# Edge slots of a graph layer sorted with the values as weights, and turned back by one more matmul

## The edit

The operands of the 18 sorting matmuls change places: `vals` (50 columns) is loaded as weights and `ohr` (128 columns) moves, so the sum is 50 by 128 instead of 128 by 50. ScalarE copies that sum to a new bf16 tile `turned_s` (`keep_slots`), one more matmul against the identity turns it back (`turn_slots`), and `store_slots` copies it to `routed` as before. On TensorE the sorting goes from the front of a step to its end, `kvyz` is cut into `kv` and `qyz` with the turn between them; ScalarE's `kv_act` is cut likewise. On VectorE `values` is done one step later, in the same place of the step's order, and `hot_block` waits for it.

```diff
--- before.py
+++ after.py
@@ -329,6 +329,7 @@
         pb("behind_attention", [128, BEHIND])
         oht = pb("oht", [128, RING + TAIL, 2, 128], BF16)
         ohs = pb("ohs", [128, RING + TAIL, 2, 256], BF16)
+        turned_s = pb("turned_s", [2 * NI, 2, 128], BF16)
         phase.close()
 
 
@@ -347,7 +348,7 @@
         s_e, p_ix, v_sub, v_oh, pe_e, v_agg = (sem(n) for n in (
             "s_e", "p_ix", "v_sub", "v_oh", "pe_e", "v_agg"))
         g_in = [sem(f"g_in{k}") for k in range(UN)]
-        p_ve, a_kp = sem("p_ve"), sem("a_kp")
+        p_ve, a_kp, pe_tt, a_tt = sem("p_ve"), sem("a_kp"), sem("pe_tt"), sem("a_tt")
         s_rt, s_ew, f_st, f_ag, f_mean, f_rs, f_xf, f_tr, f_xt, f_lg, f_lb = (sem(n) for n in (
             "s_rt", "s_ew", "f_st", "f_ag", "f_mean", "f_rs", "f_xf", "f_tr", "f_xt", "f_lg", "f_lb"))
         z_out, f_top, f_oe, pe_rank, f_pg, f_up, f_slot, p_eid, v_tok = (sem(n) for n in (
@@ -667,9 +668,15 @@
         def _(act):
             def store_slots(g, par):
 
+                act.wait_ge(pe_tt, g + 1)
+                act.copy(routed[:, :, :, bass.ds(g, 1)].rearrange("p k i a -> p k (i a)"),
+                         ps[:, 7, 128:128 + 2 * NI].rearrange("p (k i) -> p k i", k=2)).then_inc(a_rv, 1)
+
+            def keep_slots(g, par):
+
                 act.wait_ge(pe_rt, g + 1)
-                act.copy(routed[:, :, :, bass.ds(g, 1)].rearrange("p k i a -> p k (i a)"),
-                         ps[:, 7, 0:2 * NI].rearrange("p (k i) -> p k i", k=2)).then_inc(a_rv, 1)
+                wait(act, pe_tt, g - 1)
+                act.copy(turned_s[:, par], ps[0:2 * NI, 7, 0:128]).then_inc(a_tt, 1)
 
             def less_mean(s):
 
@@ -718,6 +725,9 @@
                 act.activation(kx[:, par], kx[:, par], ACT.Exp, scale=-1.0).then_inc(a_kx, 1)
                 act.wait_ge(a_ql, s + 1)
                 act.activation(qx[:, par], qx[:, par], ACT.Exp, scale=-1.0).then_inc(a_qx, 1)
+
+            def yz_act(s, par):
+
                 act.wait_ge(pe_yz, s + 1)
 
                 if isinstance(s, int):
@@ -736,7 +746,7 @@
             for h, w in ((wkv_h, w_raw[:, 0]), (wyz_h, w_raw[:, 1]), (wq_h, wq_raw[:])):
                 act.copy(h, w).then_inc(a_wh, 1)
             act.wait_ge(s_id, 4)
-            run_mixed(act, [(AHEAD + 1, NS, of_pair(norm)), (LATE + 2, NG, store_slots), (AHEAD + 3, NS, kv_act), (AHEAD + 2, NS, xt_high),
+            run_mixed(act, [(AHEAD + 1, NS, of_pair(norm)), (LATE + 3, NG, keep_slots), (AHEAD + 3, NS, kv_act), (LATE + 3, NG, store_slots), (AHEAD + 3, NS, yz_act), (AHEAD + 2, NS, xt_high),
                             (AHEAD, NS, of_pair(less_mean))], PEEL)
 
             def keep_turned(g, par):
@@ -827,9 +837,14 @@
                 pe.wait_ge(v_val, g + 1)
                 wait(pe, a_rv, g)
                 for c in range(GC):
-                    mm = pe.matmul(ps[:, 7, 0:2 * NI], ohr[par][:, c // 2, :, c % 2], vals[par][:, :, :, c].rearrange("p k i -> p (k i)"),
+                    mm = pe.matmul(ps[0:2 * NI, 7, 0:128], vals[par][:, :, :, c].rearrange("p k i -> p (k i)"), ohr[par][:, c // 2, :, c % 2],
                                    start=(c == 0), stop=(c == GC - 1))
                 mm.then_inc(pe_rt, 1)
+
+            def turn_slots(g, par):
+
+                pe.wait_ge(a_tt, g + 1)
+                pe.matmul(ps[:, 7, 128:128 + 2 * NI], turned_s[:, par], ident_b[0:2 * NI, 0:2 * NI], start=True, stop=True).then_inc(pe_tt, 1)
 
             def tr(s, par):
 
@@ -847,7 +862,7 @@
                         mm = pe.matmul(out, t[:, par, c, :], w[:, c, :], start=(n == 0 and c == 0), stop=(n == 2 and c == 1))
                 return mm
 
-            def kvyz(s, par):
+            def kv(s, par):
 
                 pe.wait_ge(a_xh, s + 1)
                 pe.wait_ge(v_xl, s + 1)
@@ -856,6 +871,9 @@
                 wait(pe, a_kp, s - 1)
                 wait(pe, a_v, s - 1)
                 project(ps[0:NB, 2 + par, :], par, wkv_h, wkv_l).then_inc(pe_kv, 1)
+
+            def qyz(s, par):
+
                 project(ps[0:NB, 0, 256:512], par, wq_h, wq_l).then_inc(pe_q, 1)
                 wait(pe, a_hi, s - 1)
                 wait(pe, a_y, s - 1)
@@ -874,8 +892,8 @@
                                    skip_group_check=True)
                 mm.then_inc(pe_cx, 1)
 
-            run_mixed(pe, [(LATE + 2, NG, route), (AHEAD + 5, NS, context), (AHEAD + 3, NS, kvyz), (AHEAD + 2, NS, tr), (LATE, NG, ranks)],
-                      PEEL)
+            run_mixed(pe, [(AHEAD + 5, NS, context), (AHEAD + 3, NS, kv), (LATE + 3, NG, turn_slots), (AHEAD + 3, NS, qyz), (AHEAD + 2, NS, tr),
+                           (LATE, NG, ranks), (LATE + 2, NG, route)], PEEL)
             fit()
             pe.wait_ge(r_fit, 1)
             fast = pe.value_load(fits[0:1, 0:1], min_val=0, max_val=1)
@@ -1156,6 +1174,7 @@
             def hot_block(g, par):
 
                 wait(v, r_prod, g - 1)
+                wait(v, v_val, g - 1)
                 col = blk[:, bass.ds(g * GC, GC)].rearrange("p (a c) -> p a c", a=1).to_broadcast([128, NI, GC])
                 v.tensor_tensor(ohI[par].rearrange("p (i c) -> p i c", c=GC), col, iota_i.rearrange("p (i c) -> p i c", c=GC),
                                 ALU.is_equal).then_inc(r_oh, 1)
@@ -1229,7 +1248,7 @@
                 v.tensor_tensor(yt[:, par, 0:D], ps[0:NB, 4 + par, 0:D], yt[:, par, D:2 * D].bitcast(F32), ALU.subtract).then_inc(v_lo, 1)
 
             run_mixed(v, [(AHEAD, NS, stats1), (LATE + 1, NG, pick_rank), (AHEAD, NS, stats2),
-                          (AHEAD + 3, NS, xt_low), (LATE, NG, hot_block), (LATE + 1, NG, sum_rank), (LATE, NG, count_own), (LATE, NG, values), (LATE + 1, NG, hot_rank), (AHEAD + 4, NS, low)],
+                          (AHEAD + 3, NS, xt_low), (LATE, NG, hot_block), (LATE + 1, NG, sum_rank), (LATE, NG, count_own), (LATE + 1, NG, values), (LATE + 1, NG, hot_rank), (AHEAD + 4, NS, low)],
                       PEEL, {LATE - 1: first_part, LATE + 2: second_part, LATE + 9: third_part})
             checks()
             fit()
```

## The program it belongs to

```python
xn = _layernorm(x)
# graph part: mean over the edges of a node
agg = segment_sum(xn[dst], src); cnt = segment_sum(ones, src)
gnn = xn @ W1.T + b1 + (agg / maximum(cnt, 1)) @ W2.T + b2
# linear attention with 8 heads, elu(.) + 1 on q and k
q, k, v = elu(xn @ Wq.T) + 1, elu(xn @ Wk.T) + 1, xn @ Wv.T
attn = (q @ (k.T @ v)) / maximum(q @ k.sum(), 1e-6) @ Wproj.T + bproj
x = x + gnn + attn
# one expert of 32 for each token, picked by argmax
x = x + relu(relu(_layernorm(x) @ We1 + be1) @ We2 + be2)
```

## Baseline

| | |
|---|---|
| median of 3 runs | 1362.64 us (1360.84 to 1368.29) |
| profiled execution | 1366.82 us, its span 1365.0 us |
| TensorE (PE) busy | 1264.7 us, 93% of the span |
| VectorE (DVE) busy | 1124.1 us, 82% |
| ScalarE (ACT) busy | 663.5 us, 49% |
| GpSimd (POOL) busy | 415.2 us, 30% |
| mean granted clock of TensorE | 0.97 |

### Profiler output for the unedited kernel

One profiled execution on the slowest core, in us unless ns is written; L12 is line 12 of the kernel. 1 busy time (PEld: TensorE's weight loads), 2 busy tenths in 40 slices (PEclk: granted clock), 3 DMA queues, 4 the chain that ended last, 5 costly groups with the idle time before them and its releaser, 6 DMA issues.

```text
span 1365.0 us, 33825 instructions
## 1 busy us (share of the span) xinstructions
PE 1264.7 (93%) x9659; PEld 1139.8 (84%) x9659; DVE 1124.1 (82%) x4219; ACT 663.5 (49%) x1553; POOL 415.2 (30%) x508
## 2 busy tenths in 40 slices
PE   1897999999799989999999999999999999985994
PEld 1786888888677979999999999999999999974773
DVE  4899999999899658888888788888888878874773
ACT  3564666666322434444444444444444444433772
POOL 6464566556300001111111111111111111113775
PEclk9898999999899989999999999999999999996998
DMA  9320111111364910000000000000000000043661
GB/s 233 55 70 28 43 39 39 43 38 44 109 193 135 260 27 9 8 8 8 8 14 9 8 8 8 8 8 8 8 8 13 11 8 8 8 132 109 202 175 34
DMA packets 55609, 74.37 MB, mean 54 GB/s; under 512 B 15660, under 2 KB 37662, under 8 KB 55372
## 3 DMA queue, kind: packets, MB, share of 16 engines
q1 hardware_dynamic: 36685, 41.14, 11.8%
q0 software_dynamic: 18064, 31.41, 8.4%
q10 hardware_dynamic: 816, 1.31, 0.3%
HBM read 37.43 MB, written 40.44 MB: 57 GB/s over the span
## 4 chain that ended last, share of the span: by engine, by line
PE 79%; DVE 8%; DMA 6%; issue 4%; POOL 1%; DVEq 0%; SPq 0%; POOLq 0%; ACT 0%; ACTq 0%
PE ps L938 21%; PE ps L939 20%; PE ps L847 13%; PE ps L928 9%; PE ps L830 6%; DMA tokens_in<-nobody 3%; PE ps L1068 2%; PE ps L1077 2%; PE ps L872 2%; DVE x_sb L1341 1%; PE ps L1058 1%; DVE den L1274 1%; DMA ends<-in_pairs 1%; PE ps L948 1%; DMA xs<-tokens_in 1%
## 5 line engine op out<-in xcount | busy, mean ns | idle before, releaser
L938 PE MATMUL ps<-yy,cnt_T 128*126 128x258 f32 x2450 | 663.6, 303 | 7.4 <-DVE x_sb L1341 5.9
L939 PE MATMUL ps<-yy,cnt_T 128*126 128x256 f32 x2450 | 611.7, 281 | 0.0
L756 ACT CAST cnt_T<-ps 128x512 fp32r<-128x512 f32 x625 | 359.3, 579 | 413.1 <-PE ps L928 410.2
L938 PEld LDWEIGHTS ps<-yy,cnt_T 128*126 128x126 f32 x2450 | 461.2, 188 | 16.4 <-DVE x_sb L1341 9.6
L939 PEld LDWEIGHTS ps<-yy,cnt_T 128*126 128x126 f32 x2450 | 460.9, 188 | 0.0
L1312 DVE TENSOR_SCALAR ohs<-iota_b,cols 128x256 bf16<-128x256 bf16 x1225 | 350.7, 286 | 0.0
L1311 DVE TENSOR_SCALAR oht<-iota_b,cols 128x128 bf16<-128x128 bf16 x1225 | 314.4, 257 | 11.4 <-PE ps L928 5.5
L928 PE MATMUL ps<-ohs,oht 128*128 128x256 bf16 x1225 | 238.3, 278 | 5.0 <-DVE ohs L1312 5.0
L640 POOL DMA_INDIRECT tokens_in<-x_sb,slot_u x50 | 62.3, 1246 | 325.9 <-DVE slot_u L1428 207.3
L624 POOL TENSOR_SCALAR fve<-x_sb 125x1 f32<-125x1 f32 x50 | 16.2, 323 | 316.7 <-DVE x_sb L1361 273.5
L928 PEld LDWEIGHTS ps<-ohs,oht 128*128 128x128 bf16 x1225 | 76.6, 99 | 31.9 <-DVE ohs L1312 5.2
(11 more groups left out here) (200 smaller groups left out, 1999.5 us busy)
## 6 DMA issues: line engine op xcount, KB each, us to landing
y_table<-yt SPq DMA_DIRECT2D x50, 250.0 KB
yy<-y_table POOLq DMA_DIRECT2D x6, 1792.0 KB, 11.6
tokens_in<-nobody SPq DMA_DIRECT2D x2, 5200.0 KB, 33.8
xs<-tokens_in SPq DMA_DIRECT2D x40, 260.0 KB, 3.4
x_sb<-in_x POOLq DMA_DIRECT2D x1, 4928.0 KB, 31.9
w_sb<-in_w SPq DMA_DIRECT2D x1, 2088.1 KB
w_sb<-in_w SPq DMA_DIRECT2D x1, 2048.0 KB
yy<-y_table POOLq DMA_DIRECT2D x1, 1536.0 KB, 7.7
```

Of the source, the lines that this page charges most:

```text
L756: act.copy(cnt_T[par][:].rearrange("p t h n -> p (t h n)"), ps[:, BANK[par], 0:(256 if par == 2 else 512)]).then_inc(a_cn, 1)
L938: pe.matmul(ps[0:NB + 1, 2 + h, 0:D + 2], w, yy[:, g, D:YW], start=(first and t == 0), stop=False)
L939: mm = pe.matmul(ps[0:NB + 1, 2 + h, 0:D], w, yy[:, g, 0:D], start=False, stop=(last and g == NG - 1))
```

## Timing with the edit

The kernel now needs 2.0% more time.

The changed kernel takes 1390.88 us in the median of 4 runs (1389.49 to 1393.63) against 1363.45 us before: a ratio of 1.0205, 95% interval 1.019 to 1.0221. It is 27.4 us slower. The profiled execution took 1389.49 us, its span is 1387.8 us, and the granted clock of TensorE is 0.97 in both kernels.

What follows compares the result with a forecast made beforehand. VectorE was taken to bound the first stage, its step unchanged. From 1362.6 us, less 1.2 for prod's waits and 1 for TensorE's restart, plus 1 for one more step: about 1361; predicted 1360.5 us, range 1348 to 1367.

Steps and rivals of the forecast that it cites:

- relief of TensorE would turn into its waiting: First stage: TensorE gets 0.3 to 0.5 us less work per step, which becomes waits because VectorE's step isn't shortened.
- a restart of TensorE: First stage, where TensorE restarts after VectorE's long preparation: a gain of perhaps 1 us.
- one more step: End of the first stage: one added step with a round trip to ScalarE, a loss of about 1 us.
- the 1.2 us of `prod`'s waits: First stage: VectorE's only wait on TensorE, 1.2 us over 35 steps, counted as a gain.
- 18 sorting matmuls fall from 1.65 to 1.06 us: Sorting in each first-stage step: moving 128 columns at a projection's 0.46 ns a column, about 59 ns per matmul instead of 92.
- The turn was put down at about 0.1 us: First-stage step on TensorE: the extra turning matmul gives back about 0.1 us of the sorting's saving.
- VectorE is the tighter one: First stage: both engines show 34.00 us busy, but VectorE was taken to set the pace, waiting on TensorE only 1.2 us.
- 8.1 us for which the sorting's weight loads waited for `ohr`: First stage: TensorE's sorting waited 8.1 us for ohr, given as a sign that VectorE is tighter.
- The rival that TensorE's added waits lengthen each step: First stage: waits for ScalarE's copy or a lower clock add 0.3 us a step, 1377 us; slower by over 0.5%: 0.12.

## Afterwards

### Why the prediction was wrong

The forecast was 1360.5 us, no change; the kernel took 1390.88 us against 1363.45.

**The main cause.** The sorting matmuls read the values 36 bytes apart. That read set their time before, with the values as the moving operand, and the swap left it in place on the weight side, so it bought nothing to pay for the turn and for the narrow weights. TensorE's work grew by about 0.68 us a step where it had 0.08 us of room. The changed kernel with its 50 weight columns adjacent (a probe on other values, one execution) takes 1362.66 us, and with full 128 columns and rows of weights in both the sorting and the turn it takes 1358.71 us: each of the two edits undoes the loss. The turn alone made full size gives back 10 us, to 1381.02.

**What held.** VectorE paced the step before, without idle time, and its list of operations didn't change. Moving the sorting to the end of the step and making the values one step later is free: with these two alone the kernel took 1362.83 us, ratio 1.0002. One more round trip to ScalarE costs no wait either: in the changed kernel its copy was done 1.3 us ahead of the turn's weight load. And the forecast that relief of TensorE would turn into its waiting is what happened where it was truly relieved: with full weights in both matmuls TensorE waited and the kernel took 1358.71 us. The terms of about 1 us each for a restart of TensorE and for one more step stand in no run by themselves; with the 1.2 us of `prod`'s waits they add up to 1361.4 us, 0.9 above the forecast, too little to matter here.

**The term that failed: "18 sorting matmuls fall from 1.65 to 1.06 us".** It took the price of a column from a projection, 0.46 ns, whose operands lie side by side, for operands that don't. The values lie 18 bf16 elements, 36 bytes, apart. In the kernel before, with 50 adjacent elements moving instead, and the same 128 columns of weights, the 18 took 0.53 us in place of 1.65. The swap carried the same read to the weight side, at about the same price, near 2 ns a column: 1.79 us for 18 loads of 50 columns and 3.33 us for 96 columns. With 50 adjacent columns it is 1.05 us, which is the 1.06 us of the forecast: its price was right for adjacent operands alone. So the main term was a saving of 0.59 us that came out as a loss of 0.14 by the loads, 0.19 on the chain of waits. The Trainium skill, in "SBUF — State Buffer", the note on SBUF cachelines under "Door 1: The DMA port swizzle", says that accesses that go to another line of 16 bytes (8 bf16) each time pay a penalty; by that rule, the values at 36 bytes pay for every element and `ohr` at 4 bytes doesn't, and these traces agree: 128 columns of `ohr`, with adjacent moving values, went through at 29 ns a pair. No run tried the values at a distance between 2 and 36 bytes, so where the price begins is not shown.

**The terms mis-sized or left out.** The turn was put down at about 0.1 us. It costs 0.31: with it done only for the first group a step fell from 6.92 to 6.61 us and the kernel to 1375.02. With 128 rows of weights it costs 0.12, so the rest is the price of its 50 rows. The other is what the 50 columns do at the edges of the sorting: 0.05 us more on the chain than the loads' 0.14, and 0.64 us for the context behind it where it took 0.47 (0.50 with 96 and with 128 columns, 0.64 still with 50 adjacent ones). The 0.37 us for which the loads stand still ahead of the first of 50 columns (0.09 with 96 or 128) lies mostly beside the ranks' matmuls, which count on the chain until 210.22 while that load begins at 210.15. In the Trainium skill, "TensorEngine Tiling (Array Packing)", section "Key Properties", a change of tiling mode drains the engine, and the list under "Available Configurations" has 128 rows by 64 columns; the traces agree so far as 50 columns wait and 96 don't, but the turn's load stands still for 0.28 us with full weights too. The mode itself stands in no row here, and why 50 columns or rows cost this is open.

**The margin.** TensorE was taken to have room, as "VectorE is the tighter one", by 8.1 us for which the sorting's weight loads waited for `ohr`. Those are waits of loads, which overlap the matmuls. The matmuls of the same line waited for 1.0 us in 36 steps (kernel before, 140 to 420 us):

```profile
L830 PE MATMUL ps<-vals,ohr 128*128 128x50 bf16 x648 | 66.0, 272 | 1.0 <-DVE ohr L1199 1.0
```

By the chain TensorE had 0.08 us a step, 6.23 against 6.31. With the margin that thin the sign of the sum on TensorE decided the result: 0.19 (sorting) + 0.17 (context) + 0.32 (turn and what surrounds it) = 0.68 us more work, less 0.08 is 0.60 us a step, and the step went from 6.31 to 6.92 us. The forecast had that work fall by 0.59 - 0.1 = 0.49 us. Of the 1.17 us between the two, the sorting is 0.78, the turn 0.22 and the context 0.17. The rival that TensorE's added waits lengthen each step was there, with 0.3 us and 1377 us; its size was half of the real one and its reason, waits for ScalarE or a lower clock, was wrong: the granted clock is 1.00 from 204 to 238 us in both kernels.

### What to carry to other kernels

Before swapping the operands of small matmuls, look at how far apart the elements of each lie. Here a bf16 operand read at 36 bytes a step cost about 2 ns a column, as the moving operand or as 50 or 96 columns of weights, and changing its side didn't help, but changing its layout does. Weights of all 128 columns, zeros included, can be cheaper than fewer. And when two engines both show 100%, take the margin from the chain of waits (here 0.08 us a step) before calling added work on the second one free; idle time of weight loads is no margin.

### What the runs showed of the hardware

Times of a load or a pair are those of all 18 divided by 18, with 128 moving columns but for the second item.

- A load of bf16 weights 36 bytes apart goes by the column up to 96: 99 ns for 50 and 185 ns for 96, but 75 ns for 128. The Trainium skill, "TensorE: Matmul & The Clock Gate", section "Weight-path perf modes — Fast Weight Load (FWL) and DoubleRow", says that weights of 128 columns and not FP32 are read in four chunks at once, which the step from 96 to 128 fits. It gives about 2 times as measured; at the 1.93 ns a column of 96 columns, 128 would take an estimated 247 ns, 3.3 times the 75 measured here. The 75 ns are not the pace of the moving side: with 50 adjacent columns of weights a pair takes 58 ns.
- A pair of 128 columns of weights, 4 bytes apart, and 50 adjacent moving columns takes 29 ns.
- A turn of 128 by 50 inside the projections costs more than its matmul: 0.31 us a step with 50 rows of weights, against 6.61 us for a step without it. With 128 rows, and the sorting's weights still narrow, the chain has a step of 212.06 - 205.33 = 6.73 us, 0.12 more than without the turn (L840 sorting, L890 context, L862 projections with the turn between):

```profile
205.33 1.86 PE ps L840 x18
207.19 0.64 PE ps L890 x4
207.83 1.41 PE ps L862 x6
...
209.28 2.18 PE ps L862 x12
212.06 1.86 PE ps L840 x18
```
